# Second part of the experts' down product over 128 rows in place of 48

## The edit

The second matmul of the down product takes 128 rows of `hx` and of `w_last` in place of 48. The loads and the gated product still write only the first 48; the other rows are filled with zeros once, by two VectorE fills in `finale`, between the last `gate` of the scan and `attention_rows` of the first pair of tiles.

```diff
-        w_last = over(xs, 0, [TAIL, RING, D])
+        w_last = over(xs, 0, [P, RING, D])
...
+        s_tails = signal("s_tails", 2)
...
-                sp.dma_start(w_last[:, q, :], w_tail[bass.ds(e, 1)].rearrange("o f d -> (o f) d")).then_inc(w_in_e[q].sem, 16)
+                sp.dma_start(w_last[0:TAIL, q, :], w_tail[bass.ds(e, 1)].rearrange("o f d -> (o f) d")).then_inc(w_in_e[q].sem, 16)
...
+            def blank_tails():
+
+                dve.memset(w_last[:], 0.0).then_inc(s_tails.sem, 1)
+                dve.memset(hx[:, :, 1, :], 0.0).then_inc(s_tails.sem, 1)
+                dve.wait_ge(s_tails.sem, s_tails.of(0))
...
                 gate(g, 3)
+                blank_tails()
                 attention_rows(g, early)
...
-                pe.matmul(to, hx[0:TAIL, b, 1, :], w_last[:, q, :], start=False, stop=True).then_inc(m_yo.sem, 1)
+                pe.matmul(to, hx[:, b, 1, :], w_last[:, q, :], start=False, stop=True).then_inc(m_yo.sem, 1)
```

## The computation

```python
E, K, CAP = 64, 6, 128            # I = 176 is the inner width, D = 256
xb = zeros(E, CAP, D).at[se, pos].set(xf[tok], mode='drop')
h = silu(einsum('ecd,eid->eci', xb, w1)) * einsum('ecd,eid->eci', xb, w3)
yb = einsum('eci,edi->ecd', h, w2)                 # the down product, over I = 176
contrib = yb[se, minimum(pos, CAP - 1)]
y = zeros_like(xf).at[tok].add(contrib * wf[:, None])
```

## Where the time went without the edit

| | before |
|---|---|
| median of 3 runs (lowest, highest) | 497.94 us (493.72, 500.59) |
| profiled execution: its own time, its span | 498.51 us, 496.6 us |
| mean granted TensorE clock | 0.893 of full speed |
| busy: TensorE matmul / VectorE / ScalarE / GpSimd | 82% / 56% / 43% / 45% |
| span by the chain that ended last | TensorE 46%, VectorE 16%, DMA 13%, issue 8%, ScalarE 6%, GpSimd 6% |
| largest single item of that chain | the DMA of the adds to `out`, 11% |
| expert loop, busy share of the DMA engines, slices 33 to 37 of 40 | 6, 8, 8, 9, 9 tenths |

### Profiler output for the unedited kernel

The page is one execution under the profiler, slowest core; times in us unless marked ns, Lnnn a source line. Parts: engine busy times, 40 slices in busy tenths (PEclk is TensorE's granted clock), DMA queues, the critical chain, the costliest instruction groups (busy, mean ns, idle before and its releaser), DMA issues.

```text
span 496.6 us, 8113 instructions
## 1 busy us (share of the span) xinstructions
PE 409.3 (82%) x2159; PEld 284.6 (57%) x2159; DVE 277.2 (56%) x932; ACT 214.4 (43%) x579; POOL 222.9 (45%) x238
## 2 busy tenths in 40 slices
PE   1989699899899989999998989997585399999700
PEld 0346477554687755468666546895333377777500
DVE  4577635768953567995265699564551044444400
ACT  2569425554953547494455749342120022222200
POOL 3003731030344566734445667877477035444630
PEclk9997959899799989979998997997589599999955
DMA  8402631391101125000100000010007868899135
GB/s 251 159 1 78 212 107 53 130 306 47 25 1 42 54 73 172 2 24 1 44 2 2 3 13 15 3 43 4 2 4 234 276 171 259 250 292 254 24 57 113
DMA packets 37076, 47.24 MB, mean 95 GB/s; under 512 B 10183, under 2 KB 31988, under 8 KB 36560
## 3 DMA queue, kind: packets, MB, share of 16 engines
q1 hardware_dynamic: 28416, 42.38, 27.2%
q0 software_dynamic: 8624, 4.43, 5.1%
HBM read 29.07 MB, written 36.16 MB: 131 GB/s over the span
## 4 chain that ended last, share of the span: by engine, by line
PE 46%; DVE 16%; DMA 13%; issue 8%; ACT 6%; POOL 6%; POOLq 1%; DVEq 0%; SPq 0%
DMA out<-zs,tab_s 11%; PE bank L1551 6%; PE bank L1658 5%; PE bank L1538 5%; PE bank L1651 4%; PE bank L1693 3%; PE bank L1511 3%; PE bank L1806 3%; POOL expert_rows L665 2%; PE bank L1757 2%; PE bank L1639 2%; DVE stats L1021 2%; POOL rstd L624 2%; PE bank L1744 1%; PE bank L1771 1%
## 5 line engine op out<-in xcount | busy, mean ns | idle before, releaser
L665 POOL DMA_INDIRECT expert_rows<-xf,slot_i x96 | 100.1, 1043 | 34.4 <-issue 26.6
L1070 DVE SCALAR_TENSOR_TENSOR conv<-raw,conv_w_s,conv 128x512 f32<-128x512 f32 x60 | 44.7, 750 | 16.8 <-ACT conv L823 15.4
L676 POOL TENSOR_TENSOR xdec<-xdt,e_end 128x512 f32<-128x512 f32 x15 | 20.7, 1382 | 67.5 <-issue 34.2
L1551 PE MATMUL bank<-xnt,w_in_s 128*128 128x512 f32 x80 | 42.1, 668 | 1.0 <-ACT xnt L804 1.0
L874 ACT ACTIVATE m_s<-bank,cum 128x128 f32<-128x128 f32 x128 | 35.0, 398 | 7.7 <-PE bank L1617 7.5
L683 POOL TENSOR_TENSOR y_off<-y_off,zs 128x512 f32<-128x512 f32 x12 | 18.1, 1506 | 38.4 <-DVE y_off L1212 38.4
L1658 PE MATMUL bank<-xdt,m_s 128*128 128x64 f32 x256 | 33.0, 286 | 2.5 <-DVE m_s L1187 2.5
L1658 PEld LDWEIGHTS bank<-xdt,m_s 128*128 128x128 f32 x256 | 32.9, 205 | 3.1 <-DVE m_s L1187 2.7
L764 POOL DMA_INDIRECT out<-zs,tab_s x13 | 20.1, 1548 | 26.1 <-DVE zs L1493 19.5
L764 POOL DMA_INDIRECT second_sum<-zs,tab_s x13 | 20.2, 1550 | 24.1 <-DVE zs L1493 12.4
L994 ACT ACTIVATE xdec<-bank 128x256 f32<-128x256 f32 x28 | 10.8, 385 | 45.4 <-PE bank L1900 45.4
(11 more groups left out here) (208 smaller groups left out, 910.4 us busy)
## 6 DMA issues: line engine op xcount, KB each, us to landing
m_s<-w_main SPq DMA_DIRECT2D x16, 496.0 KB, 3.5
expert_rows<-blank SPq DMA_DIRECT2D x8, 642.0 KB, 4.0
y_off<-expert_rows SPq DMA_DIRECT2D x22, 160.5 KB, 3.4
expert_rows<-blank SPq DMA_DIRECT2D x4, 802.5 KB, 8.9
raw<-w_main SPq DMA_DIRECT2D x6, 496.0 KB, 3.8
conv<-w_main SPq DMA_DIRECT2D x6, 496.0 KB, 3.6
x_s<-x SPq DMA_DIRECT2D x4, 512.0 KB, 4.4
out<-o_s SPq DMA_DIRECT2D x4, 512.0 KB, 2.9
```

Source lines behind the costliest of these rows:

```text
L665: pool.indirect_dma_start(out=rows_dram, out_offset=bass.IndirectOffsetOnAxis(ap=slot_i[:, b, t, k:k + 1], axis=0), in_=xf[:, b, t, :], in ...
L1070: dve.scalar_tensor_tensor(out=conv[:, c, :], in0=raw[:, c, j:j + GROUP], scalar=conv_w_s[:, c, j:j + 1], in1=conv[:, c, :], op0=ALU.mult, ...
L1551: ins = pe.matmul(DD[c % 2][:], w_in_s[:, k, INNER + c * P:INNER + (c + 1) * P], xnt[:, k, :], start=(k == 0), stop=(k == KD - 1))
```

## A guess before measuring

The prediction took TensorE to bound the expert loop at first and adds to DRAM its second half, with the finale's fills on the path. Sum: -2.5 + 2.0, about -0.5 us, giving 497.0 us, range 492.0 to 501.5 us.

## On the chip

The edit cost 1.4% of the run time.

| | before | after |
|---|---|---|
| median (lowest, highest), 4 runs each | 497.69 us (493.72, 500.59) | 504.38 us (502.59, 506.59) |
| ratio, 95% interval | | 1.0135 [1.0085, 1.0185] |
| ratio in a second set, 12 runs of the changed kernel | | 1.0067 [1.0033, 1.0101] |
| profiled execution: its own time, its span | 498.51, 496.6 us | 504.46, 502.6 us |

Medians are over all executions, while ratios leave out, on either side, those more than 1.5% above the fastest of the same kernel, so the two need not agree.

The account below looks back on a forecast made before the run.

Parts of the forecast that it names:

- The cost of the fills: Finale, VectorE: the two fills take about 2 to 3 us and push back the normalised rows; about 2 us reach the end.
- The gain per step: Expert loop, TensorE: the second part's extra 0.20 us goes with 128 rows, at most 5.2 us over 26 experts.
- the adds to DRAM would take half of the gain: Second half of the expert loop: VectorE already waits for adds to land, so about 2.5 us of TensorE's gain is left.
- The strongest way to the other side: Adds, slowed further by crowding loads, swallow TensorE's whole gain while the finale's fills cost their full 3 us: about 501 us.
- the two places where the forecast had the change act: The expert loop, with about 2.5 us gained, and the fills in the finale, with about 2 us lost.

## Review

### Why the prediction was wrong

The forecast was no change (497.0 us, 492.0 to 501.5); the kernel took 504.38 us in the first set and 501.93 us in the second. **The main cause of the loss that the change itself brings is the two zero fills, because they stand on the path of the last group, where they cost 2.6 to 4 us:** with the fills kept and the second product back over 48 rows the kernel was 1.27% slower than before [0.71, 1.84], with fills of one column 0.35% [-0.02, 0.73], and with the whole change but the fills moved into a wait of VectorE the ratio was 0.9988 [0.9961, 1.0015]. The first set lies higher still because, in its profiled execution at least, the finale began 4.9 us late, ahead of the fills; where that comes from is open.

- **The cost of the fills, said to be about 2 us at the end, was sized too low.** That they lie on the path was right, and so was their own time: they took 1.76 and 0.48 us, and TensorE, busy without a gap there before (4.00 us of each 4 us from 325 to 337 us), waited 2.09 us for the rows behind them. More than that reached the end. From the first 128x1024 product of the finale to the last scatter it was 78.1 to 78.6 us in the six kernels without long fills there (78.4 us before). With the fills there it was 82.3 to 82.4 us, about 4 us more, in the two executions in which the finale began on time (their adds were limited to token 0, which acts only later), and 81.0 to 81.1 us, about 2.6 us more, in the three in which it began late. In the first two TensorE's granted clock fell behind the wait, to 0.70 and 0.87 of full speed in the two following stretches of 4 us in one and 0.80 and 0.77 in the other, so part of them ran at 1.2 GHz; the stretch between two groups of transposes took 12.0 us in place of 10.0 us. With the fills moved the clock was 1.00 in both stretches. In the three late ones it stayed at 1.00 behind the same wait, and that stretch took 10.4 us. What decides between the two was not found.
- **The gain per step, said to be 0.20 us, was sized too low as well.** It was 0.34 us. The prediction counted only the way from the second part to the transposes behind it, which went from 0.63 to 0.43 us; the ways from the first part to the second (0.52 to 0.43 us) and from the transposes to the up products (0.27 to 0.22 us) became shorter too. Both late weight loads, that of the second part and that of the transposes, now start 0.21 us ahead. That is 9 us over 26 experts, not 5.2 us.
- **That the adds to DRAM would take half of the gain was the right mechanism, and too hopeful.** They took nearly all of it: from the first to the last add the loop took 71.4 to 73.1 us in three profiled executions with 48 rows and 70.6 to 72.2 us in four with 128, about 1 us less, and with the wide product alone, without fills, no gain could be measured (498.95 against 497.48 us; ratio 1.0069 [1.0032, 1.0107]). Each add to a target waits for the one before it, two experts back, and one took 6.82 us to land while weights were being loaded. Before, VectorE waited for a landing twice in the loop, 3.2 us in all, and TensorE for VectorE once, 1.2 us; after the change VectorE waited six times, 9.0 us in all and up to 3.4 us, and TensorE three times, 4.3 us in all and up to 2.9 us. Shown by loosening the order: with four targets, so that an add waits for the one four experts back, VectorE no longer waited for a landing, the loop took 68.9 us with 48 rows and 63.3 us with 128, and the kernel 495.14 and 490.55 us. The Trainium skill, "DMA: Bandwidth & Descriptors", section "Rules for kernel authors", says why the order can't just be dropped: an accumulating DMA reads its destination and writes it later, so another must wait for its semaphore; every run here kept that wait.
- **The strongest way to the other side came nearest, partly by another path.** It had the gain swallowed whole and the fills at their full 3 us, 501 us in all. The fills themselves took 2.2 us; what they added came behind them. With 2.6 to 4 us for the fills and about 1 us left of the gain the sum is about 2 to 3 us over before; the second set's 0.67% is 3.3 us.
- **The range was too narrow for the spread of single executions.** It was hardly wider than the three runs of before that were known (493.72 to 500.59 us). The first set shows 6.7 us, and in its profiled execution 4.9 us of the difference were there before the fills ran; neither of the two places where the forecast had the change act holds that part. TensorE's clock was low in other stretches than before: 0.62 of full speed from 50 to 60 us against 1.00, 0.50 from 130 to 140 us against 0.66. Kernels with the same fills in the same place began the finale at 305.42 and 306.19 us on that scale, before at 306.02 us, and one with fills of a single column as late as 313.75 us, so this does not come from the length of the fills. What sets where the low stretches fall was not found, nor whether the first set had more of them by chance alone.

### What to carry to other kernels

Filling something "once" is free only where its engine waits: the same 2.2 us of fills cost 2.6 to 4 us in front of rows that TensorE needed next, and nothing that could be measured in a wait of 3.1 us on the same engine. Before speeding up an engine that looks fully busy, look at the next limit behind it: here each step became 0.34 us shorter on TensorE, and the ordered adds to DRAM took nearly all of it back until their order was loosened. Compare several profiled executions of each kernel before reading a gain from one pair: the first pair shows the loop 2.2 us shorter, seven traces about 1 us. Keep a small product between full ones at the same number of rows where zeros cost nothing, for a change of row count showed twice here, in a late weight load at the product and another at the matmul behind it.

### What the runs showed of the hardware

- Adds whose rows are all dropped but those of one token still took 4.69 and 5.63 us to land in the middle of the loop. With ordinary adds it was 6.82 us there, while the DMA engines moved 291 GB/s, and 2.95 us at the end, at 48 GB/s.
- One wait of 2.09 us of TensorE was followed by stretches partly at 1.2 GHz in two executions (mean granted clock 0.70 and 0.80 over the 4 us from 333 us on) and not in three others of the same stage (1.00). The Trainium skill, "TensorE: Matmul & The Clock Gate", section "What's actually happening", says that the gate's observation does not start anew with a kernel, so that the point of change varies between executions; these traces fit that and do not test it.
- Single executions of the kernel before spread from 493.49 to 505.03 us over 29 runs, more than the effect of the change.
